# Gated shift mixing and FFN on eight cores: kept weights, nine raw W1 buffers, new column cuts, 4 KB stores

## The chip, the cores and the metric

One Trainium2 chip, all 8 cores, each with a quarter of one batch row (2048 of 8192 tokens). The metric is the device time in microseconds of the slowest core. TensorE (PE) multiplies, VectorE (DVE), ScalarE (ACT) and GpSimd (POOL) work element by element, SyncE (SP) issues most DMAs; GpSimd issues the casting weight loads and ScalarE the DMA transposes.

## What is computed

`LN` is a layer norm without gain, `D` = 1024, nine shifts with 0 among them, `W1` and `W2` of 4096 x 1024 and 1024 x 4096.

```
xn   = LN(x)
v    = xn @ value_W.T                       # 1024 channels
gate = sigmoid(xn @ gate_W.T)               # 9 x 1024 channels
out  = sum over k of roll(v, -shift_k) * gate_k     # shifts 0, +-1, +-4, +-16, +-32
x1   = x + LN(LN(out) * gamma + beta)
y    = LN(x1)
h    = gelu(y @ (W1 + scale * m1).T + b1)   # m1, m2: outer products of 16 token rows of y
o    = h @ (W2 + scale * m2).T + b2
x2   = x1 + LN(o)
```

## The kernel before, in words

**Gate stage.** Channels lie on partitions, tokens on the free axis. The 2048 tokens are two halves, A (y1A, 1168 columns: halo, 1024 tokens, and the extra columns for 16 lookup tokens) and B (y1B, 1088 columns). Each half has 8 channel blocks (`dgi`), each block 10 groups (`kk` 0 is the value, 1 to 9 the gates); so group g runs from 0 to 159, and group 80 is the first of half B. A group is 8 contraction steps (`ko`) by two or three column pieces, into one of two PSUM areas G (`group`, L770 to L786). The ten groups of the first block of half A come in three passes over narrower columns (`first_group`), since tokens arrive piece by piece. In half A a gate's 1041 columns are cut 347 + 347 + 347, the value's 1168 are cut 390 + 390 + 388; in half B two pieces of 512 do.

A weight of a group (128 x 1024 bf16, cast from fp32 by the DMA) lies in a ring of 11 (`wb`), loaded ten groups ahead by GpSimd (`load_w`, L579); half B loads all 80 again. ACT evicts a group: a copy for the value, a sigmoid for a gate (`evict`, L1302), into gate buffers of which each holds a pair of groups, a *unit* (U, 0 to 79, five to a block). DVE multiplies a unit with two shifted views of v and adds both products to acc (`unit`, L939). TensorE may start group g once group g-2 is evicted, and ACT may overwrite a gate buffer once the unit two before is added.

**Between the units.** DVE's program is an order written out by hand. Token tiles of half A go on during half B: `step_a` to `step_e` at the units of `JOB_U` (layer norms and residual; each waits for the tile's loads `load_ca`, L326, from the scratch an_d, and `load_cx`, L349), then ACT scales and issues a DMA transpose into y2T (`y2_turn`). From unit 50 on, after every second unit, `W1_U` sets two blocks of W1 + scale * m1 (`w1_block`, L1013): a raw W1 tile of 512 KB waits in one of three buffers `HX[i % 3]`, and the result goes to w1t. Block i of SyncE's `load_w1` (L385) waits until block i-3 is made, and stands in SyncE's program between the other loads and stores, at fixed groups (L439 to L500): two W1 loads at the third group after a W1 unit starts. SyncE takes its program in order, so a load that waits holds up all behind it; `load_ca(i)` for the tiles 1 to 4 waits for the landing of an earlier transpose (L336).

**Results of the gates.** A block's sums go back to token order: in half A through a 16-bit split and DMA transposes, in half B through TensorE. `store_an` (L316) writes each to an_d in pieces of 512 bytes, so that `load_ca` reads whole rows of 4 KB.

**FFN stage.** Four token blocks of 512. `hidden` (L824) makes 32 groups of h from w1t and y2T; `output` (L855) the results of four token tiles, in two halves `oh`. W2's 32 blocks are made by DVE during the first hidden block (`w2_block`), with buffers by `W2_SEQ`; ACT's gelu waits at the entries of `W2_FREE` before it writes over a raw buffer. `out_stats`, `out_add` and `store_out` end a tile; `output` of tile i waits for `out_add` of tile i-2 (L860). Among them DVE goes on with the steps of later tiles (L1114 to L1134).

Of the kernel before, what the change touches and what calls it, by code (L numbers as in the profile page):

```python
# [13 lines left out]
ADD = AluOpType.add  # L14
# [10 lines left out]
GW = 1041  # L25
# [93 lines left out]
W2_SEQ = [12, 0, 1, 9, 10, 11, 4, 2, 3, 13, 7, 8, 5, 6, 0, 1, 9, 10, 11, 7, 8, 5, 6, 0, 1, 9, 10, 5, 6, 14, 1, 5]  # L119
# [3 lines left out]
W2_FREE = {3: 1, 16: 8, 20: 9, 28: 10}  # L123
# [8 lines left out]
def build_nc():  # L132
# [19 lines left out]
    with contextlib.ExitStack() as outer:  # L152
# [11 lines left out]
        s_x = [sem(f"s_x_{i}") for i in range(4)]  # L164
        s_w = [sem(f"s_w_{i}") for i in range(NW)]
# [41 lines left out]
        s_w1s = [sem(f"s_w1s_{i}") for i in range(3)]  # L207
# [26 lines left out]
        gb = [at(f"gb{i}", 91648 + 8352 * i, [128, 2 * GW], F32) for i in range(2)]  # L234
# [62 lines left out]

        W2BUF = [S[1], S[2], HX[0], HX[1], HX[2], an[0], an[1]] + wq + [hs, HX[3], S[4]]
# [9 lines left out]
        def sync_prog(e):  # L308
# [7 lines left out]
            def store_an(dgi):  # L316
                if dgi < 8:
                    e.wait_ge(s_ai, 2 * dgi + 2)
                else:
                    e.wait_ge(s_te, F["acc", dgi, 1] + 1)  # L320
                e.dma_start(_ap(an_d, (dgi // 8) * 1024 * D + (dgi % 8) * 128,
                                [[D, 128], [128 * D, 8], [1, 128]]),
                            _ap(an[dgi % 2], 0, [[D, 128], [128, 8], [1, 128]])
                            ).then_inc(s_st[dgi % 2], 16)

            def load_ca(i):  # L326
                j = i + 1
                if i == 0:
                    e.wait_ge(s_st[0], 64)
                    e.wait_ge(s_st[1], 64)  # L330
                elif i <= 4:
                    p = j - 2 if i < 4 else 4
                    if p == 0:
                        e.wait_ge(s_tf, F["y2", 0] + 1)
                    else:
                        e.wait_ge(s_yt[p % 2], yt(p))  # L336
# [10 lines left out]
                e.dma_start(S[ca_of(j)][:, :], an_d.ap()[i * 128:(i + 1) * 128, :]).then_inc(s_ca[i % 2], 16)  # L347
# [91 lines left out]
            for g in range(NG):  # L439
# [50 lines left out]
                if g == 153:  # L490
                    load_w1(29)
                    load_w1(30)
                    load_ca(4)
                    load_cx(4)
                    load_w2(3)
                if g == 155:
                    load_w1(31)
                    load_w2(4)
# [54 lines left out]
        def pool_prog(e):  # L553
# [82 lines left out]
            for p in range(NG):  # L636
                if p + 10 < NG:
                    load_w(p + 10)
                if p == 20:
# [64 lines left out]
        def tensor_prog(e):  # L704
# [44 lines left out]
            def early_group(kk, a, b):  # L749
                c0 = 0 if kk == 0 else 32  # L750
                for ko in range(KO):
                    t = e.matmul(G[kk][:, a - c0:b - c0], wb[kk][:, ko * 128:(ko + 1) * 128],
                                 y1A[:, ko * WA + a:ko * WA + b], start=(ko == 0), stop=(ko == KO - 1))
                return t

            def first_group(ps, kk):
                n = 10 * ps + kk
                a, b = V_CUT[ps] if kk == 0 else (32 + G_CUT[ps][0], 32 + G_CUT[ps][1])
                if ps == 0:
                    e.wait_ge(s_w[kk], 16)  # L760
# [4 lines left out]
                for ko in range(KO):  # L765
                    t = e.matmul(G[n % 2][:, 0:b - a], wb[kk][:, ko * 128:(ko + 1) * 128],  # L766
# [3 lines left out]
            def group(g):  # L770
                half, kk = g // 80, g % 10
                src, w = (y1A, WA) if half == 0 else (y1B, WB)
                if kk == 0:
                    chunks = [(0, 390), (390, 390), (780, 388)] if half == 0 else \
                        [(64, 512), (576, 512)]
                elif half == 0:
                    chunks = [(32, 347), (379, 347), (726, 347)]
                else:
                    chunks = [(32, 512), (544, 512)]
                e.wait_ge(s_w[g % NW], 16 * (g // NW + 1))  # L780
                e.wait_ge(s_gev, g + 19)
                for ko in range(KO):
                    for b, (c, n) in enumerate(chunks):
                        t = e.matmul(G[g % 2][:, b * 512:b * 512 + n], wb[g % NW][:, ko * 128:(ko + 1) * 128],  # L784
# [9 lines left out]
            e.wait_ge(s_w[0], 16)  # L794
            early_group(0, 0, 384)
            fill_l1(3)
            e.wait_ge(s_w[1], 16)
# [26 lines left out]
            def hidden(b, mg):  # L824
# [10 lines left out]
                for ko in range(KO):  # L835
                    t = e.matmul(Hp[m % 3][:, :], w1t[:, ko * H + mg * 128:ko * H + (mg + 1) * 128],  # L836
# [60 lines left out]
        def vector_prog(e):  # L897
# [115 lines left out]
            def w1_block(i):  # L1013
# [7 lines left out]
                if ko == 0:  # L1021
                    e.wait_ge(s_e[j % 2], 16 * (j // 2 + 1))
                e.wait_ge(s_w1s[i % 3], 16 * (i // 3 + 1))
                row = HX[3] if j % 2 else S[0]
                c = ko * 16 + 2 * j + 1
                e.scalar_tensor_tensor(w1t[:, ko * H + j * D:ko * H + (j + 1) * D], row[:, :],  # L1026
                                       oddT[:, c:c + 1], HX[i % 3][:, :], MUL, ADD).then_inc(s_w1u, 1)
# [94 lines left out]
            out_stats(0)  # L1122
            step_a(8)
            step_b(8)
            out_add(0)
# [51 lines left out]
        def scalar_prog(e):  # L1177
# [124 lines left out]
            def evict(g):  # L1302
# [3 lines left out]
                if kk == 0:  # L1306
# [3 lines left out]
                    if half == 0:  # L1310
                        e.copy(_ap(vv, 0, [[WB, 128], [390, 2], [1, 390]]),
                               _ap(p, 0, [[1536, 128], [512, 2], [1, 390]]))
                        e.copy(vv[:, 780:1056], p[:, 1024:1300])
                        e.copy(vh[:, dgi * 64:dgi * 64 + 32], p[:, 1268:1300])
                        e.copy(vh[:, dgi * 64 + 32:dgi * 64 + 64], p[:, 1380:1412])
                        e.copy(vl[:, 32:80], p[:, 1300:1348])
                        e.copy(vl[:, 0:32], p[:, 1348:1380])
                        e.copy(vv[:, 1056:1088], p[:, 1380:1412]).then_inc(s_gev, 1)
# [165 lines left out]
```

## Time and profile before

| | |
|---|---|
| median of 3 runs | 1065.4 us (1065.02 to 1068.04) |
| the profiled execution | 1071.18 us |
| its span (slowest core, core 1) | 1069.6 us |
| spans of the cores | 1055.1 to 1069.6 us |
| TensorE busy on core 1 | 1030.7 us (96%) |
| DVE / ACT / POOL busy | 642.6 / 379.8 / 269.9 us |
| DMA moved | 150.19 MB, mean 140 GB/s |

Busy time is from one profiled execution, on its slowest core. A row of the timeline gives the start, the length, engine and line, the operation with its tiles and how often it stands there in a run without a break; a bracket gives idle time of the engine before it and what ended it. A matmul's own length holds its way through the array (some 380 ns for 512 columns), so rates come from start to start.

### The profile page before, as it was taken

What the parts mean: (1) busy time and instruction counts of PE and PEld (TensorE: products, weight loads), DVE (VectorE), ACT (ScalarE), POOL (GpSimd) and SP (SyncE); (2) the same over time, 40 slices, a digit from 0 to 9 for tenths busy, and PEclk for the clock granted to TensorE, in tenths of its full rate; (3) what the DMA queues carried; (4) which work ended last, traced back from release to release, by engine and by line L of the source; (5) the groups of instructions that cost most, each with busy time, mean ns of one, the idle gap of its engine ahead of it and who ended that gap; (6) DMA issues with size and microseconds to landing.
All of it is one profiled execution on the core that took longest, in us unless ns stands there. A gap on an engine that the chain in (4) does not pass through costs nothing.

```text
span 1069.6 us, 15659 instructions; the slowest of 8 cores (1055.1 to 1069.6 us)
## 1 busy us (share of the span) xinstructions
PE 1030.7 (96%) x5464; PEld 530.1 (50%) x5464; DVE 642.6 (60%) x700; ACT 379.8 (36%) x482; POOL 269.9 (25%) x437
## 2 busy tenths in 40 slices
PE   3999999999999999989898999999999999999997
PEld 2566666666664444444343444444444444444444
DVE  3747555755665899695969899665453454320033
ACT  4634444535443453332332344103420243023200
POOL 5333223312211454340523100321320122110010
PEclk9999999999999999999999999999999999999999
DMA  9698999986999789799695769455332234210012
GB/s 213 146 180 138 129 114 148 119 126 96 122 107 186 125 142 182 184 191 220 151 238 159 240 196 342 156 150 185 115 123 79 99 99 119 79 60 21 1 59 79
DMA packets 106765, 150.19 MB, mean 140 GB/s; under 512 B 48120, under 2 KB 64504, under 8 KB 106688
## 3 DMA queue, kind: packets, MB, share of 16 engines
q0 software_dynamic: 23040, 41.95, 29.1%
q1 hardware_dynamic: 41408, 96.74, 28.7%
q10 hardware_dynamic: 42240, 10.49, 8.3%
q8 instruction: 45, 0.74, 0.3%
q14 instruction: 32, 0.26, 0.1%
HBM read 155.36 MB, written 25.26 MB: 169 GB/s over the span
## 4 chain that ended last, share of the span: by engine, by line
PE 73%; DMA 10%; DVE 8%; issue 4%; POOL 3%; ACT 1%; SPq 0%; DVEq 0%; ACTq 0%; POOLq 0%
PE G L784 30%; PE Hp L836 20%; PE Op L864 20%; DMA y2T<-Sb 6%; DMA HX<-w 3%; DVE gb L959 2%; DVE acc L968 1%; PE G L766 1%; DMA xs<-xin 1%; POOL chs L559 1%; POOL chs L570 1%; DVE w1t L1026 1%; DVE bnb L903 1%; POOL chs L563 1%; DVE bnb L904 1%
## 5 line engine op out<-in xcount | busy, mean ns | idle before, releaser
L784 PE MATMUL G<-y1B,wb 128*128 128x512 bf16 x1280 | 280.1, 380 | 9.9 <-ACT gb L1331 7.1
L784 PE MATMUL G<-y1A,wb 128*128 128x347 bf16 (+1 forms) x1680 | 253.7, 313 | 0.0
L836 PE MATMUL Hp<-y2T,w1t 128*128 128x512 bf16 x1024 | 222.5, 379 | 0.0
L864 PE MATMUL Op<-w2t,h 128*128 128x512 bf16 x992 | 214.8, 379 | 0.0
L784 PEld LDWEIGHTS G<-y1A,wb 128*128 128x128 bf16 x1680 | 163.5, 97 | 90.0
L784 PEld LDWEIGHTS G<-y1B,wb 128*128 128x128 bf16 x1280 | 125.1, 98 | 161.2 <-issue 14.7
L959 DVE TENSOR_TENSOR gb<-gb,v 128x2048 f32<-128x2048 f32 x60 | 137.3, 2288 | 85.3 <-ACT gb L1328 73.1
L836 PEld LDWEIGHTS Hp<-y2T,w1t 128*128 128x128 bf16 x1024 | 100.0, 98 | 120.9 <-issue 1.3
L968 DVE TENSOR_TENSOR acc<-acc,gb 128x1024 f32<-128x1024 f32 (+1 forms) x120 | 149.7, 1248 | 16.6 <-DVE gb L959 5.5
L864 PEld LDWEIGHTS Op<-w2t,h 128*128 128x128 bf16 x992 | 97.1, 98 | 117.0
L582 POOL DMA_DIRECT2D wb<-wg x160 | 88.0, 552 | 253.7 <-PE G L784 241.9
L1390 ACT ACTIVATE h<-Hp,b1c 128x512 bf16<-128x512 f32 x128 | 88.0, 687 | 145.2 <-PE Hp L836 145.2
L1331 ACT ACTIVATE gb<-G 128x1024 f32<-128x1024 f32 x72 | 73.6, 1025 | 158.3 <-PE G L784 116.8
L559 POOL TENSOR_SCALAR chs<-chs,cst 128x1 f32<-128x1 f32 (+1 forms) x51 | 43.3, 848 | 269.7 <-DVE chs L907 269.7
L1328 ACT ACTIVATE gb<-G 128x1041 f32<-128x1041 f32 x63 | 65.5, 1040 | 126.5 <-PE G L784 126.5
L1053 DVE TENSOR_TENSOR Op<-Op,S 128x512 f32<-128x512 f32 x30 | 20.9, 696 | 116.8 <-PE Op L864 116.8
L1396 ACT ACTIVATE Op<-Op,ots 128x1024 f32<-128x1024 f32 x15 | 17.7, 1177 | 116.0 <-POOL ots L610 116.0
L559 POOL TENSOR_SCALAR ots<-ots,cst 128x1 f32<-128x1 f32 x16 | 4.7, 296 | 201.2 <-DVE ots L1061 189.3
L1066 DVE TENSOR_TENSOR S<-S,Op 128x1024 f32<-128x1024 f32 x15 | 18.3, 1220 | 51.7 <-ACT Op L1396 47.2
L1263 ACT ACTIVATE Sb<-S,chs 128x1024 bf16<-128x1024 f32 x16 | 19.8, 1236 | 70.2 <-POOL chs L570 70.2
L1005 DVE SCALAR_TENSOR_TENSOR S<-S,chs,S 128x1024 f32<-128x1024 f32 (+1 forms) x17 | 21.8, 1282 | 38.0 <-DMA S<-xo 33.1
L563 POOL TENSOR_TENSOR chs<-chs,cst 128x1 f32<-128x1 f32 (+1 forms) x51 | 40.8, 799 | 7.6
(109 smaller groups left out, 653.4 us busy)
## 6 DMA issues: line engine op xcount, KB each, us to landing
wb<-wg POOLq DMA_DIRECT2D x160, 256.0 KB, 7.8
HX<-w SPq DMA_DIRECT2D x36, 512.0 KB, 8.3
xs<-xin SPq DMA_DIRECT2D x17, 512.0 KB, 7.2
an_d<-an SPq DMA_DIRECT2D x16, 512.0 KB, 5.9
S<-xo SPq DMA_DIRECT2D x16, 512.0 KB, 4.2
S<-an_d SPq DMA_DIRECT2D x16, 512.0 KB, 4.6
x_d<-S SPq DMA_DIRECT2D x16, 512.0 KB, 3.0
S<-x_d SPq DMA_DIRECT2D x16, 512.0 KB, 3.2
```

Of the source, the lines that this page charges most:

```text
L559: e.tensor_scalar(st[0:n, c + 3:c + 4], st[0:n, c + 1:c + 2], cst[0:n, 0:1], None, ADD).then_inc(s_pl, 1)
L563: return e.tensor_tensor(st[0:n, c + 2:c + 3], st[0:n, c + 3:c + 4], cst[0:n, 1:2], POW)
L582: e.dma_start(wb[g % NW][:, :], wg_d.ap()[g % 80, :, :]).then_inc(s_w[g % NW], 16)
L784: t = e.matmul(G[g % 2][:, b * 512:b * 512 + n], wb[g % NW][:, ko * 128:(ko + 1) * 128], src[:, ko * w + c:ko * w + c + n], start=(ko == 0 ...
L836: t = e.matmul(Hp[m % 3][:, :], w1t[:, ko * H + mg * 128:ko * H + (mg + 1) * 128], y2T[b % 2][:, ko * 512:(ko + 1) * 512], start=(ko == 0) ...
L864: t = e.matmul(Op[i % 2][:, oh * 512:(oh + 1) * 512], h[:, ko * 512 + sub * 128:ko * 512 + (sub + 1) * 128], _ap(w2t, oh * 16384 + ko % 8 ...
L959: t = e.tensor_tensor(gp, gp, _ap(vv, 32 - s, [[WB, 128], [2 * s, 2], [1, 1024]]), MUL)
L968: e.tensor_tensor(a[:, 0:w], a[:, 0:w], gt[:, q * GW:q * GW + w], ADD).then_inc(s_add, 1)
L1005: e.scalar_tensor_tensor(cx[0:n, :], ca[0:n, :], st[0:n, 6:7], cx[0:n, :], MUL, ADD).then_inc(s_vd, 1)
L1328: e.activation(_ap(gb[U % 2], c, [[2 * GW, 128], [347, 3], [1, 347]]), _ap(p, 0, [[1536, 128], [512, 3], [1, 347]]), AF.Sigmoid).then_inc( ...
L1331: e.activation(gb[U % 2][:, c:c + 1024], p[:, 0:1024], AF.Sigmoid).then_inc(s_gev, 1)
L1390: e.activation(h[:, mg * 512:(mg + 1) * 512], Hp[m % 3][:, :], AF.Gelu, bias=b1c[:, mg:mg + 1]).then_inc(s_gel, 1)
```

## The change

- The ten weights of the first channel block get buffers of their own (`wk`), loaded once and used in the three first passes and again for groups 80 to 89. The ring serves groups 10 to 79 and 90 to 159; groups 90 to 100 are loaded at program points p = 75 to 85 and not 80 to 90.
- W1: nine raw buffers, the three HX and six (`R`) in the upper part of w1t's own room, five of them over `wk`; w1t is laid out in the order in which its blocks are made, and `hidden` reads it so. Loads 0 to 3 are issued at SyncE's group 71, 4 to 8 at group 91 (waiting for groups 81, 83, .. 89 to end), the others after the W1 unit that frees their buffer. Blocks 20 and up also wait until the block before is written.
- Half A's cuts: gates 352 + 352 + 336 (1040 columns), the value 384 + 384 + 400. A gate is evicted by two sigmoids, of 704 and 336 columns. GW 1041 becomes 1056.
- `store_an` of blocks 8 to 15 (half B) writes whole rows of 4 KB, and `load_ca` of tiles 8 to 15 gathers pieces of 512 bytes.
- W2's buffers 2, 3, 4 are used in that order, `W2_FREE` accordingly; `out_add(0)` stands before `step_a(8)`.

```diff
-GW = 1041
+GW = 1056
...
-W2_SEQ = [12, 0, 1, 9, 10, 11, 4, 2, 3, 13, 7, 8, 5, 6, 0, 1, 9, 10, 11, 7, 8, 5, 6, 0, 1, 9, 10, 5, 6, 14, 1, 5]
+W2_SEQ = [12, 0, 1, 9, 10, 11, 2, 3, 4, 13, 7, 8, 5, 6, 0, 1, 9, 10, 11, 7, 8, 5, 6, 0, 1, 9, 10, 5, 6, 14, 1, 5]
...
-W2_FREE = {3: 1, 16: 8, 20: 9, 28: 10}
+W2_FREE = {3: 1, 16: 7, 20: 8, 24: 9, 28: 10}
+W1_SEQ = [0, 1, 2, 8, 3, 4, 5, 6, 7, 0, 1, 2, 8, 3, 4, 5, 6, 7, 0, 1, 2, 8, 5, 6, 7, 0, 1, 2, 8, 0, 1, 2]
+def w1_prev(i):
+    return [k for k in range(i) if W1_SEQ[k] == W1_SEQ[i]][-1]
+def w1_due(n):
+    return [i for i in range(9, 32) if max(w1_prev(k) for k in range(9, i + 1)) // 2 == n]
+def ring(g):
+    return g - 10 if g < 80 else g - 20
+def slot(g):
+    return (ring(g) + 9) % NW
...
+        wk = [at(f"wk{i}", 40960 + 2048 * i, [128, D], BF16) for i in range(10)]
+        R = [at(f"R{i}", 40960 + 4096 * i, [128, D], F32) for i in range(6)]
...
+        W1BUF = [HX[0], HX[1], HX[2]] + R
...
             def load_w1(i):
-                if i >= 3:
-                    e.wait_ge(s_w1u, i - 2)
-                e.dma_start(HX[i % 3][:, :], w1_d.ap()[i, :, :]).then_inc(s_w1s[i % 3], 16)
+                if 4 <= i < 9:
+                    e.wait_ge(s_gmm, 102 + 2 * (i - 4))
+                elif i >= 9:
+                    e.wait_ge(s_w1u, w1_prev(i) + 1)
+                b = W1_SEQ[i]
+                e.dma_start(W1BUF[b][:, :], w1_d.ap()[i, :, :]).then_inc(s_w1s[b], 16)
...
+                if g == 71:
+                    for i in range(4):
+                        load_w1(i)
                 if g == 85:
                     load_cx(0)
-                    for i in range(3):
+                if g == 91:
+                    for i in range(4, 9):
                         load_w1(i)
...
-                    if g == ug(U) + 2 and U < 75:
-                        load_w1(2 * n + 3)
-                        load_w1(2 * n + 4)
+                    if g == ug(U) + 2 and U <= 75:
+                        for i in w1_due(n):
+                            load_w1(i)
...
             def load_w(g):
-                if g >= NW:
-                    e.wait_ge(s_gmm, g - NW + 21)
-                e.dma_start(wb[g % NW][:, :], wg_d.ap()[g % 80, :, :]).then_inc(s_w[g % NW], 16)
+                if g < 10:
+                    e.dma_start(wk[g][:, :], wg_d.ap()[g, :, :]).then_inc(s_wk[g], 16)
+                    return
+                if 90 <= g <= 100:
+                    e.wait_ge(s_gmm, g + 5)
+                elif g > 10:
+                    e.wait_ge(s_gmm, g + 10)
+                e.dma_start(wb[slot(g)][:, :], wg_d.ap()[g % 80, :, :]).then_inc(s_w[slot(g)], 16)
...
-                    chunks = [(0, 390), (390, 390), (780, 388)] if half == 0 else \
+                    chunks = [(0, 384), (384, 384), (768, 400)] if half == 0 else \
                         [(64, 512), (576, 512)]
                 elif half == 0:
-                    chunks = [(32, 347), (379, 347), (726, 347)]
+                    chunks = [(32, 352), (384, 352), (736, 336)]
...
-                    e.activation(_ap(gb[U % 2], c, [[2 * GW, 128], [347, 3], [1, 347]]),
-                                 _ap(p, 0, [[1536, 128], [512, 3], [1, 347]]), AF.Sigmoid).then_inc(s_gev, 1)
+                    e.activation(_ap(gb[U % 2], c, [[2 * GW, 128], [352, 2], [1, 352]]),
+                                 _ap(p, 0, [[1536, 128], [512, 2], [1, 352]]), AF.Sigmoid)
+                    e.activation(gb[U % 2][:, c + 704:c + 1040], p[:, 1024:1360], AF.Sigmoid).then_inc(s_gev, 1)
...
+                if i >= 20:
+                    e.wait_ge(s_w1u, i - 1)
...
             out_stats(0)
+            out_add(0)
             step_a(8)
             step_b(8)
-            out_add(0)
```

For half B's results, in `store_an` and `load_ca`:

```diff
+                    e.dma_start(_ap(an_d, dgi * 128 * D, [[D, 128], [1, D]]),
+                                an[dgi % 2][:, :]).then_inc(s_st[dgi % 2], 16)
...
+                    e.dma_start(_ap(S[ca_of(j)], 0, [[D, 128], [128, 8], [1, 128]]),
+                                _ap(an_d, 8 * 128 * D + (i - 8) * 128, [[D, 128], [128 * D, 8], [1, 128]])
```

## Rows read from the trace of the kernel before

**Rows 1.** The page's first line.

```profile
span 1069.6 us, 15659 instructions; the slowest of 8 cores (1055.1 to 1069.6 us)
```

**Rows 2.** Spans and granted clock of two cores.

```profile
core 1: 1069.6 us, clock 0.996
...
core 7: 1055.1 us, clock 0.998
```

**Rows 3.** TensorE's timeline on core 1: start, length (us), engine, line, operation.

```profile
27.84 3.19 PE L766 MATMUL G<-y1A,wb 128*128 128x448 bf16 x16
30.87 0.61 PE L717 MATMUL Tb<-id_b,xnb 128*128 128x128 bf16 x8
...
62.99 253.65 PE L784 MATMUL G<-y1A,wb 128*128 128x390 bf16 x1680
316.48 17.43 PE L784 MATMUL G<-y1B,wb 128*128 128x512 bf16 x80
...
469.13 7.07 PE L784 MATMUL G<-y1B,wb 128*128 128x512 bf16 x32 [2.88 <-ACT v L1321]
...
510.30 3.61 PE L784 MATMUL G<-y1B,wb 128*128 128x512 bf16 x16 [2.15 <-ACT gb L1331]
515.72 1.06 PE L727 MATMUL T<-id_f,acc 128*128 128x128 f32 x8 [1.80 <-DVE acc L968]
...
570.13 22.40 PE L784 MATMUL G<-y1B,wb 128*128 128x512 bf16 x96 [4.03 <-ACT gb L1331]
...
594.08 20.88 PE L784 MATMUL G<-y1B,wb 128*128 128x512 bf16 x96 [0.66 <-ACT gb L1331]
...
622.32 0.63 PE L727 MATMUL T<-id_f,acc 128*128 128x128 f32 x4 [1.11 <-DVE acc L968]
...
785.08 55.42 PE L864 MATMUL Op<-w2t,h 128*128 128x512 bf16 x256
840.33 55.42 PE L836 MATMUL Hp<-y2T,w1t 128*128 128x512 bf16 x256
```

**Rows 4.** TensorE's timeline on core 7.

```profile
606.76 0.63 PE L727 MATMUL T<-id_f,acc 128*128 128x128 f32 x4 [0.31 <-DVE acc L968]
...
687.74 27.79 PE L864 MATMUL Op<-w2t,h 128*128 128x512 bf16 x128 [0.94 <-DVE S L1066]
```

**Rows 5.** DVE's waits, 316 to 615 us, core 1, then core 7: total, times, longest.

```profile
DVE w1t L1026 <- DMA HX<-w: 32.3, 4, 11.3
...
DVE w1t L1026 <- DMA HX<-w: 10.1, 4, 5.4
```

**Rows 6.** The chain of waits on core 1: start, length, what.

```profile
408.04 19.74 DMA y2T<-Sb
...
429.05 12.23 DMA HX<-w
```

**Rows 7.** Instruction groups by form on ACT: busy us, mean ns, idle before.

```profile
L1328 ACT ACTIVATE gb<-G 128x1041 f32<-128x1041 f32 x63 | 65.5, 1040 | 126.5 <-PE G L784 126.5
...
L1300 ACT ACTIVATE gb<-G 128x448 f32<-128x448 f32 x9 | 4.9, 542 | 3.7 <-PE G L766 3.7
```

**Rows 8.** Stretch 570 to 573 us, core 1: engines' busy us, then PEclk, DMA share, GB/s.

```profile
570.00:573.00 3.00, 2.87 (x7) 1.02 (x8) 2.72 (x4) 0.91 (x1) 2.29 (x2) 0.50 0.00 0
```

**Rows 9.** DMA queues (share of 16 engines) and DMA issues (KB, us to landing).

```profile
q0 software_dynamic: 23040, 41.95, 29.1%
q1 hardware_dynamic: 41408, 96.74, 28.7%
...
an_d<-an SPq DMA_DIRECT2D x16, 512.0 KB, 5.9
...
S<-an_d SPq DMA_DIRECT2D x16, 512.0 KB, 4.6
```

**Rows 10.** ScalarE's timeline on core 1, the last transpose of the third token block.

```profile
794.94 1.23 ACTq L1276 DMA_TRANSPOSE y2T<-Sb  x1
```

More of the change, by code:

```diff
@@ L164, in build_nc @@
         s_x = [sem(f"s_x_{i}") for i in range(4)]
+        s_wk = [sem(f"s_wk_{i}") for i in range(10)]
         s_w = [sem(f"s_w_{i}") for i in range(NW)]
@@ L206, in build_nc @@
         s_e = [sem(f"s_e_{i}") for i in range(2)]
-        s_w1s = [sem(f"s_w1s_{i}") for i in range(3)]
+        s_w1s = [sem(f"s_w1s_{i}") for i in range(9)]
         s_w1u = sem("s_w1u")
@@ L233, in build_nc @@
         v = [at(f"v{i}", 82944 + 4352 * i, [128, WB], F32) for i in range(2)]
-        gb = [at(f"gb{i}", 91648 + 8352 * i, [128, 2 * GW], F32) for i in range(2)]
+        gb = [at(f"gb{i}", 91648 + 8448 * i, [128, 2 * GW], F32) for i in range(2)]
         wb = [at(f"wb{i}", 108544 + 2048 * i, [128, D], BF16) for i in range(NW)]
@@ L320, in store_an @@
                     e.wait_ge(s_te, F["acc", dgi, 1] + 1)
[L321 to L324, printed above, removed]
+                if dgi < 8:
+                    e.dma_start(_ap(an_d, dgi * 128, [[D, 128], [128 * D, 8], [1, 128]]),
+                                _ap(an[dgi % 2], 0, [[D, 128], [128, 8], [1, 128]])
+                                ).then_inc(s_st[dgi % 2], 16)
+                else:
+                    e.dma_start(_ap(an_d, dgi * 128 * D, [[D, 128], [1, D]]),
+                                an[dgi % 2][:, :]).then_inc(s_st[dgi % 2], 16)
             def load_ca(i):
@@ L346, in load_ca @@
                         e.wait_ge(s_st[1], 128)
-                e.dma_start(S[ca_of(j)][:, :], an_d.ap()[i * 128:(i + 1) * 128, :]).then_inc(s_ca[i % 2], 16)
+                if i < 8:
+                    e.dma_start(S[ca_of(j)][:, :],
+                                an_d.ap()[i * 128:(i + 1) * 128, :]).then_inc(s_ca[i % 2], 16)
+                else:
+                    e.dma_start(_ap(S[ca_of(j)], 0, [[D, 128], [128, 8], [1, 128]]),
+                                _ap(an_d, 8 * 128 * D + (i - 8) * 128, [[D, 128], [128 * D, 8], [1, 128]])
+                                ).then_inc(s_ca[i % 2], 16)
             def load_cx(i):
@@ L636, in pool_prog @@
             for p in range(NG):
-                if p + 10 < NG:
+                if p + 10 < 80 or 100 < p + 10 < NG:
                     load_w(p + 10)
+                if 90 <= p + 15 <= 100:
+                    load_w(p + 15)
                 if p == 20:
@@ L773, in group @@
                 if kk == 0:
-                    chunks = [(0, 390), (390, 390), (780, 388)] if half == 0 else \
+                    chunks = [(0, 384), (384, 384), (768, 400)] if half == 0 else \
                         [(64, 512), (576, 512)]
                 elif half == 0:
-                    chunks = [(32, 347), (379, 347), (726, 347)]
+                    chunks = [(32, 352), (384, 352), (736, 336)]
                 else:
                     chunks = [(32, 512), (544, 512)]
-                e.wait_ge(s_w[g % NW], 16 * (g // NW + 1))
+                kept = 80 <= g < 90
+                wt = wk[kk] if kept else wb[slot(g)]
+                if not kept:
+                    e.wait_ge(s_w[slot(g)], 16 * (ring(g) // NW + 1))
                 e.wait_ge(s_gev, g + 19)
@@ L793, in tensor_prog @@
             e.wait_ge(s_te, F["l1", 2] + 1)
-            e.wait_ge(s_w[0], 16)
+            e.wait_ge(s_wk[0], 16)
             early_group(0, 0, 384)
             fill_l1(3)
-            e.wait_ge(s_w[1], 16)
+            e.wait_ge(s_wk[1], 16)
             early_group(1, 32, 384)
@@ L835, in hidden @@
                 for ko in range(KO):
-                    t = e.matmul(Hp[m % 3][:, :], w1t[:, ko * H + mg * 128:ko * H + (mg + 1) * 128],
+                    t = e.matmul(Hp[m % 3][:, :], _ap(w1t, (mg // 8 * 8 + ko) * D + mg % 8 * 128, [[32 * D, 128], [1, 128]]),
                                  y2T[b % 2][:, ko * 512:(ko + 1) * 512], start=(ko == 0), stop=(ko == KO - 1))
@@ L1022, in w1_block @@
                     e.wait_ge(s_e[j % 2], 16 * (j // 2 + 1))
-                e.wait_ge(s_w1s[i % 3], 16 * (i // 3 + 1))
+                if i >= 20:
+                    e.wait_ge(s_w1u, i - 1)
+                b = W1_SEQ[i]
+                e.wait_ge(s_w1s[b], 16 * W1_SEQ[:i + 1].count(b))
                 row = HX[3] if j % 2 else S[0]
                 c = ko * 16 + 2 * j + 1
-                e.scalar_tensor_tensor(w1t[:, ko * H + j * D:ko * H + (j + 1) * D], row[:, :],
-                                       oddT[:, c:c + 1], HX[i % 3][:, :], MUL, ADD).then_inc(s_w1u, 1)
+                e.scalar_tensor_tensor(w1t[:, i * D:(i + 1) * D], row[:, :],
+                                       oddT[:, c:c + 1], W1BUF[b][:, :], MUL, ADD).then_inc(s_w1u, 1)
             def w2_block(i):
```

27 lines of the change are left out of this document (12 added, 15 removed).

## The prediction

> **What bounds the kernel now.** I began with the page's first line and the spans of the cores. The profiled execution spans 1069.6 us on core 1 and took 1071.18 us, so 1.58 us lie outside the span; core 7 ran the same program in 1055.1 us [rows 1, 2]. The reader should see the 14.5 us between two cores with equal work: no engine's total explains them, only waits can.
>
> Next, TensorE's timeline on core 1 [rows 3]. From 62.99 us (group 10) its rows follow each other with hardly a hole until 469.13; there begin the idle times in brackets: 2.88, 2.15, 1.80, 4.03, 0.66 and 1.11 us, 12.63 us together. They are charged to ACT evictions and to DVE additions. After 622.32 there is none. Core 7 has two in the same range, 0.31 us and 0.94 us [rows 4]. So TensorE's work is the floor, and the waits of the second gate half (316 to 615 us) set how far a core lies above it.
>
> Why do they arise? What DVE waited for [rows 5]: on core 1, 32.3 us for transfers of raw W1 in four waits, the longest 11.3 us; on core 7 10.1 us, the longest 5.4 us, and there TensorE never stood. DVE thus hides a delay of 5.4 us and not 11.3. The chain of waits names what delayed the transfer [rows 6]: from 408.04 the DMA transpose into y2T takes 19.7 us, SyncE issues nothing meanwhile since its next loads wait for it, and only at 429.05 starts the W1 load that DVE awaits, 12.2 us more. Three raw buffers hold one and a half turns of W1 work (two blocks each), too little for these 33 us.
>
> **The cut of the columns.** Two stretches of aligned 512-column matmuls start 55.25 us apart for 256 of them, 785.08 to 840.33 [rows 3]: 215.8 ns each, against 512/2.4 = 213.3 ns, so 2.5 ns on top. In the first pass 16 matmuls of 448 columns, also from multiples of 16, take 30.87 - 27.84 = 3.03 us, 189.4 ns each against 186.7: 2.7 ns on top [rows 3]. So the law is columns/2.4 + 2.5 ns. The first gate half from group 10 has 63 gate groups of 8 x 1041 columns and 7 value groups of 8 x 1168, 590,072 in 1680 matmuls: 245.86 + 4.20 = 250.06 us. The rows have 316.48 - 62.99 = 253.49 us. These 3.43 us lie over the law only here, and here alone two of three pieces start at a column that is no multiple of 16 (379, 726, 390, 780): 3.1 ns for each of 1120 matmuls. No row separates the start from the odd count, but the new cut makes both multiples of 16. It has 1040 columns in a gate group, 504 fewer in all: another 0.21 us. Bounds: 0.21 us if the excess has another cause, 3.64 us if all of it goes. I take 3.64, since both stretches that obey the law are aligned ones. It comes off every core, since TensorE stands nowhere in this half.
>
> Against this stands the Trainium skill, "TensorE: Matmul & The Clock Gate", section "Wait — 56ns, not 53.3ns?": start to start is N/2.4 GHz plus about 2.5 ns, whatever the columns' place. By that rule the cut would save 0.21 us and the sum below be 3.43 us higher; the trace agrees with it at 512 and 448 columns and not in the first half.
>
> ScalarE pays: a gate's sigmoid in the first half becomes two instructions. From 1040 ns for 1041 columns and 542 ns for 448 the fixed share of one is some 0.17 us [rows 7]; 63 of them are 10.6 us of ACT. A group takes TensorE 3.6 us, and its eviction must end only before the group after next: 1.2 us fits, I cost it at nothing. Were that cover gone it would be up to 10.6 us, and the eviction would show as TensorE's releaser.
>
> **W1: nine raw buffers, order of making.** The first four loads move ahead in SyncE's queue, past one gate-result store and the first residual load; five more follow before the first block is used. Then each turn loads what will be needed some seven blocks later, instead of one to three. Seven blocks are three and a half turns of two units, 13.8 us each (four groups of 16 matmuls at 215.8 ns), 48 us: more than the 33 us of [rows 6]. The four W1 waits of DVE go, and with them those of TensorE. Of 12.63 us I leave 0.31 us, what core 7 shows at the same place [rows 4]: 12.32 us gained on core 1. After the 4.03 us wait the granted clock is 0.50 for the stretch 570 to 573 [rows 8], its 1.2 GHz level, after TensorE had stood idle; the 96 matmuls from 570.13 take 22.40 us against 20.88 for the 96 from 594.08 [rows 3]: 1.52 us more, gained too. Bounds of this term: from nothing (another wait steps in) to 13.8 us. What is late next: the residual and gate-result loads, which still stand behind the transposes in SyncE's queue. In [rows 5] they cause no wait on either core, so their units come late enough.
>
> New waits. Loads 4 to 8 wait for groups 81 to 89, the last of which ends near 351 us (316.48 plus ten groups of 3.45). Behind them in SyncE's queue is the store of the small lookup rows, which needs group 96, near 375 us: nothing is held up. Blocks 20 and up wait for DVE's own previous write: a tenth of a microsecond each at most, 12 times, beside DVE's slack. The new layout of w1t changes addresses only.
>
> **Kept weights.** Ten of 160 weight loads go, and GpSimd issues those of groups 90 to 100 five groups earlier at the same distance in time. The cast queue's share is 29.1% of 16 engines' span for 160 loads, 1.95 us each: 19.5 us of DMA time free near 280 to 350 us. A 0.52 MB load on SyncE's queue costs 28.7% of 1069.6 us by 0.52/96.74, 1.66 us [rows 9]; the nine early W1 loads need 15 us of it. TensorE waited for no weights before, so: nothing.
>
> **4 KB stores.** Eight stores of 512-byte pieces become contiguous, and eight loads in the output stage become gathers of such pieces. Before, the store in pieces lands in 5.9 us and the whole-row load in 4.6 (medians) [rows 9]; those are the near bounds, some 1.3 us later per load. Cover: the last transpose of the third token block is issued at 794.94 [rows 10] and TensorE takes that block up at 840.33. Nothing.
>
> **out_add(0) earlier.** On core 7 TensorE waits 0.94 us at 687.74 for this addition [rows 4], which in the old order stands behind two steps of a later token tile. Core 1 has no such wait, since it comes there late; with its W1 waits gone it would inherit one. So the edit keeps 0.94 us out of core 1 and takes it off core 7. W2's new buffer order only relaxes two ScalarE waits that never bind: nothing.
>
> **Sum.** 1071.18 - 3.64 - 12.32 - 1.52 = **1053.7 us**. Check from core 7: 1055.1 + 1.58 - 3.64 - 0.94 = 1052.1. The median of the runs shown, 1065.4, lies 5.8 us under the profiled execution; I read that as shorter stalls without the profiler, over the same floor. As the forecast sits at the floor, I compare it with the median directly: 11.7 us faster.
>
> **Rivals.** (a) The excess of the first half is not the starts, as the page's rule has it: 1053.7 + 3.4 = 1057.1 us. For it: no row isolates the cause. Against it: two aligned stretches obey the law.
> (b) Another wait takes W1's place in the second gate half: SyncE's queue still stands behind 20 us transposes, and residual loads come next. Half of 13.8 us would stay: 1060.6 us. For it: the transposes are untouched. Against it: DVE waited for those loads nowhere there.
> (c) The change doesn't do what it says: without the profiler the excess over the floor was something else and stays, and the columns don't matter: 1065 us.
> (d) Slower: the gathers. If a load of 1024 pieces of 512 bytes took the 19.7 us of the element-wise transpose in [rows 6], each of four in a token block came 15.1 us later, 60.4 us against the 45.4 us of cover (840.33 - 794.94), twice: 30 us, 1083.7 us. It decides once a gather takes over 4.6 + 45.4/4 = 16 us, and turns the sign near 18 us. Against it: a store of the same pieces landed in 5.9 us under more DMA load.
>
> **How the numbers follow.** Forecast 0.64, (a) 0.13, (b) 0.13, (c) 0.05, (d) 0.05. The range reaches from 1051.5 us (core 7's sum, a little under) over (a) to (b)'s 1060.5; outside lie (c), (d) and the tails of (b) and the forecast, about 0.19. About 0.3%, 3.2 us, is what a measurement of this kernel can tell from no change: the forecast, (a) and (b) are faster, 0.90; (c) is same, 0.05; (d) slower, 0.05.
>
> **What would show it.** The stretch from the first 1680 matmuls of the first half to the first of the second: 249.9 us if the starts were it, 253.3 if not. DVE's waits for raw W1: gone, and no TensorE wait over 0.5 us between 316 and 615 us on most cores; the clock at 1.0 throughout. Spans of all cores within some 2 us. Wrong if DVE waits for residual or gate-result loads instead, if TensorE waits for ACT in the first half, or if blocks one to three start late behind y2T.

## The result, and the profile after

The changed kernel takes 1058.1 us (median of 4 runs) where the kernel before takes 1066.7 (4 runs beside it). The ratio is 0.9887, with a 95% interval of 0.9846 to 0.9929, so the change is faster by about 1.1%. The forecast of 1053.7 us was 4.4 us too low; its range holds the result. As a gain, 11.7 us were forecast and the medians lie 8.6 us apart. Single executions of most kernels here came out far longer, with one die at a lower clock; the ratios and what is called "the runs that count" leave them out, so a median can stand higher than its ratio says.

The profiled execution took 1055.44 us, 1.7 us over the forecast, which had been worked out from a profiled execution too. Its spans, by core (us and mean granted clock):

```profile
core 0: 1053.9 us, clock 0.997
core 1: 1052.5 us, clock 0.999
...
core 6: 1049.5 us, clock 0.998
core 7: 1052.8 us, clock 0.999
```

The spread of 14.5 us between the cores [rows 2] has shrunk to 4.4. TensorE's timeline on core 0, with the same columns as [rows 3]:

```profile
62.77 250.01 PE L837 MATMUL G<-y1A,wb 128*128 128x384 bf16 x1680
312.62 17.43 PE L837 MATMUL G<-y1B,wk 128*128 128x512 bf16 x80
...
377.57 20.88 PE L837 MATMUL G<-y1B,wb 128*128 128x512 bf16 x96 [0.18 <-ACT gb L1388]
...
434.57 34.70 PE L837 MATMUL G<-y1B,wb 128*128 128x512 bf16 x160
...
603.63 0.63 PE L777 MATMUL T<-id_f,acc 128*128 128x128 f32 x4 [0.30 <-DVE acc L1021]
```

The first row against the second: the 1680 matmuls take 312.62 - 62.77 = 249.85 us, 3.64 less than before. Between 313 and 600 us only a wait of 0.18 us is left. Core 1, which had 11.5 us of waits there before, now waits for this in all, from 60 us to the end (total, times, longest):

```profile
PE Op L917 <- DVE S L1122: 3.1, 1, 3.1
PE T L777 <- DVE acc L1021: 0.3, 1, 0.3
PE G L837 <- ACT gb L1388: 0.2, 1, 0.2
```

What DVE waited for from 316 to 615 us on core 0 (total, times, longest), its three longest rows; raw W1 is in no row of the whole answer:

```profile
DVE gb L1012 <- ACT gb L1388: 28.2, 19, 5.5
DVE acc L1021 <- DVE gb L1012: 5.9, 32, 0.5
DVE gb L1012 <- ACT gb L1386: 1.9, 1, 1.9
```

DVE now waits for gates that TensorE has yet to make, which is how it should stand behind the bound engine. ACT's two sigmoids of a gate in half A, by form (busy us, mean ns, idle before):

```profile
L1384 ACT ACTIVATE gb<-G 128x704 f32<-128x704 f32 x63 | 47.7, 758 | 120.2 <-PE G L837 119.0 <-DVE acc L1021 1.2
...
L1386 ACT ACTIVATE gb<-G 128x336 f32<-128x336 f32 x63 | 28.0, 445 | 0.0
```

They take 1.20 us against 1.04 [rows 7], and nobody waits for them in that half. What is left stands in the output stage, TensorE's timeline on core 7:

```profile
656.02 41.60 PE L917 MATMUL Op<-w2t,h 128*128 128x512 bf16 x192
700.25 13.97 PE L917 MATMUL Op<-w2t,h 128*128 128x512 bf16 x64 [2.63 <-DVE S L1122]
```

The wait of 0.94 us at 687.74 [rows 4] is gone, and 64 matmuls later stands one of 2.63 us for the *second* `out_add`. By core it is 2.1, 3.1, 0.4, 1.9, 0.9, 2.6, 0.6 and 2.6 us, 1.8 in the mean. Before, five cores waited for the *first* addition, 2.8, 0, 0.9, 0, 0.7, 1.0, 0 and 0.9 us from core 0 to 7, 0.8 in the mean. The longest of these, in the timeline of core 0 before:

```profile
693.39 29.15 PE L864 MATMUL Op<-w2t,h 128*128 128x512 bf16 x128 [2.79 <-DVE S L1066]
```

Cores 1 and 7 alone did not show how common and how long this wait was. On core 7 before, the chain into it held the load of gate results for `step_a(8)`, which then stood ahead of the addition:

```profile
677.47 3.65 DMA S<-an_d
```

The chain of waits on core 7 after the change tells where its 2.63 us come from (start, length, what; the longest pieces):

```profile
640.08 9.13 DMA an<-w
649.30 1.29 DVE w2t L1097
650.66 5.51 DMA an<-w
656.26 1.21 DVE w2t L1097
...
696.77 0.34 POOL ots L613
697.53 1.19 ACT Op L1453
698.88 1.23 DVE S L1122
700.25 1.89 PE Op L917 x8
```

Two W2 loads, of 9.1 and 5.5 us, lead into the last W2 block, and from its end an unbroken chain of token steps leads to the addition. I call *the end of the W2 chain* the end of the last W2 block after the first hidden matmul: 57.1 us in the mean over the cores before, 59.3 us after, though DVE has the same work there. Its waits for W2 on core 7 between 596 and 660 us:

```profile
DVE w2t L1097 <- DMA an<-w: 4.2, 4, 1.9
...
DVE w2t L1097 <- DMA S<-w: 0.5, 1, 0.5
DVE w2t L1097 <- DMA wq<-w: 0.5, 2, 0.3
```

Before, the same core waited 2.2 us there. On core 0 the wait, 2.09 us, was also followed by a stretch at the lower clock, 1.2 GHz (columns as in [rows 8]); on core 1, after 3.13 us, the granted clock stayed at 1.00 from 700 to 706 us:

```profile
700.00:703.00 3.00, 3.00 (x8) 1.03 (x7) 1.57 (x2) 0.00 (x0) 0.00 (x0) 0.50 0.89 236
```

### The profile page after: what moved, and what is told of

Read it like the earlier page. It is cut to its first block, busy times and chain, and to the rows that moved or that the text cites. A ratio compares the mean times of both kernels' runs of the same rounds, so it can differ in the third digit from the quotient of the medians.

```text
span 1053.9 us, 15704 instructions; the slowest of 8 cores (1049.5 to 1053.9 us)
## 1 busy us (share of the span) xinstructions
PE 1026.9 (97%) x5464; PEld 531.3 (50%) x5464; DVE 644.1 (61%) x700; ACT 384.0 (36%) x545; POOL 253.2 (24%) x427
## 4 chain that ended last, share of the span: by engine, by line
PE 85%; DMA 5%; DVE 5%; issue 2%; ACT 2%; POOL 1%; SPq 0%; DVEq 0%; ACTq 0%; POOLq 0%
PE G L837 49%; PE Op L917 17%; PE Hp L889 16%; DMA S<-w 2%; PE G L816 1%; DMA xs<-xin 1%; DMA S<-an_d 1%; DMA wq<-w 1%; DMA an_d<-an 1%; DVE w2t L1097 1%; PE T L777 1%; DVE bnb L956 1%; DVE bnb L957 1%; DVE gb L981 1%; PE G L802 0%
## 5 line engine op out<-in xcount | busy, mean ns | idle before, releaser
L837 PE MATMUL G<-y1A,wb 128*128 128x352 bf16 (+1 forms) x1680 | 250.0, 312 | 0.0
L837 PE MATMUL G<-y1B,wb 128*128 128x512 bf16 x1120 | 243.4, 379 | 0.2 <-ACT gb L1388 0.2
L837 PEld LDWEIGHTS G<-y1B,wb 128*128 128x128 bf16 x1120 | 109.4, 98 | 130.8 <-issue 0.9
L630 POOL DMA_DIRECT2D wb<-wg x140 | 77.0, 551 | 279.3 <-PE G L837 268.9
L602 POOL TENSOR_SCALAR chs<-chs,cst 128x1 f32<-128x1 f32 (+1 forms) x51 | 37.3, 731 | 242.6 <-DVE chs L960 242.6
L1384 ACT ACTIVATE gb<-G 128x704 f32<-128x704 f32 x63 | 47.7, 758 | 120.2 <-PE G L837 119.0
L606 POOL TENSOR_TENSOR chs<-chs,cst 128x1 f32<-128x1 f32 (+1 forms) x51 | 38.2, 750 | 7.6
```

Source lines behind the costliest of these rows:

```text
L602: e.tensor_scalar(st[0:n, c + 3:c + 4], st[0:n, c + 1:c + 2], cst[0:n, 0:1], None, ADD).then_inc(s_pl, 1)
L606: return e.tensor_tensor(st[0:n, c + 2:c + 3], st[0:n, c + 3:c + 4], cst[0:n, 1:2], POW)
L630: e.dma_start(wb[slot(g)][:, :], wg_d.ap()[g % 80, :, :]).then_inc(s_w[slot(g)], 16)
L837: t = e.matmul(G[g % 2][:, b * 512:b * 512 + n], wt[:, ko * 128:(ko + 1) * 128], src[:, ko * w + c:ko * w + c + n], start=(ko == 0), stop= ...
L1384: e.activation(_ap(gb[U % 2], c, [[2 * GW, 128], [352, 2], [1, 352]]), _ap(p, 0, [[1536, 128], [512, 2], [1, 352]]), AF.Sigmoid)
```

## The experiments

Runs of one group shared a chip, and chips differ: the kernel before had medians of 1074.9, 1078.0 and 1076.5 us in the three groups below, 1066.7 above. I therefore read the steps from the traces first, and times against runs of the same chip. "Wait in the output stage" is TensorE's idle time there as a mean over eight cores, "W2 end" the end of the W2 chain as defined above.

### The cut undone

```diff
-                    chunks = [(32, 352), (384, 352), (736, 336)]
+                    chunks = [(32, 347), (379, 347), (726, 347)]
```

with the value's cut and the single sigmoid of before.

> The change with the old column cut of half A (347 + 347 + 347 and 390 + 390 + 388, one sigmoid). Theory (starts off a multiple of 16 columns cost about 3 ns each): the stretch of the 1680 matmuls of half A from group 10 on goes from the changed kernel's 249.9 us back to 253.5 us, and every core's span grows by 3.6 us, so some 1058 us for the slowest core where the changed kernel has 1053.9 us. Rival (the saving in half A came from something else, such as fewer DMAs beside it): the stretch stays near 250 us and the time within 1 us.

Measured: 1062.4 us (6 runs, 1061.8 to 1063.8), 0.9884 of the kernel before (0.9834 to 0.9935). TensorE's timeline on core 0:

```profile
63.03 253.65 PE L837 MATMUL G<-y1A,wb 128*128 128x390 bf16 x1680
316.73 3.62 PE L837 MATMUL G<-y1B,wk 128*128 128x512 bf16 x16
```

253.70 us against 249.85 (253.49 and 253.70 on the eight cores, against 249.85 to 250.07), and the waits for raw W1 stay away. So it is the cut, and not the fewer DMAs, that gave the 3.6 us. This chip did not run the changed kernel, so the total isn't compared to it.

### Where the pieces start, and how long they are

```diff
+                    chunks = [None, [(32, 352), (384, 352), (736, 336)],
+                              [(32, 352), (385, 352), (737, 336)],
+                              [(32, 352), (386, 352), (738, 336)],
+                              [(32, 352), (392, 352), (744, 336)],
+                              [(32, 351), (384, 351), (736, 335)],
+                              [(33, 352), (385, 352), (737, 336)],
+                              [(32, 344), (384, 344), (736, 328)]][g // 10]
```

> The changed kernel, with another place or length of the column pieces of the gates in each channel block of half A (the results of blocks 2 to 7 are thereby not the reference's): block 1 as changed (starts 32, 384, 736; 352, 352, 336 columns); block 2 the second and third start 1 later; block 3 2 later; block 4 8 later; block 5 aligned starts with odd lengths 351, 351, 335; block 6 all three starts 1 later; block 7 aligned starts with lengths 344, 344, 328, multiples of 8. Theory (it is the start): per matmul start to start columns/2.4 + 2.5 ns in blocks 1, 5 and 7; in blocks 2 and 3 and 4 the second and third piece 3 ns more, in block 6 all three. Rival (it is the odd length): block 5 and 7 are 3 ns over the law and blocks 2, 3, 4, 6 on it.

Measured from the starts of single matmuls in the trace, the 216 of a block's nine gates, core 5 (cores 0 and 7 agree to 0.003 us but for block 7 of core 0); the law is columns/2.4 + 2.5 ns each:

```
block  starts          columns        us      over the law
1      32  384  736    352 352 336    31.740   0.00
2      32  385  737    352 352 336    31.983   0.24
3      32  386  738    352 352 336    31.863   0.12
4      32  392  744    352 352 336    31.740   0.00
5      32  384  736    351 351 335    31.740   0.09
6      33  385  737    352 352 336    32.228   0.49
7      32  384  736    344 344 328    31.020   0.00
before 32  379  726    347 347 347    32.219   0.45
```

Both theories were partly wrong. The start is the larger part: one column late on two pieces costs 0.24/144 = 1.7 ns per such matmul, two columns late 0.9 ns, eight late nothing, and one late on all three 2.3 ns for each of 216. In block 6 the first piece, late for the first time, adds another 0.245 us over block 2, 3.4 ns for each of its 72, so the cost per matmul is not one constant. An odd length costs too, but only what the next even length would: 0.09 us is one more column on each. So multiples of 8 do as well as multiples of 16; four columns late was not tried. The cut of before has both faults: 0.09 us of its 0.45 are odd lengths, and the other 0.36 us, 2.5 ns for each of 144, go with its starts at 379 and 726, 3 and 6 columns past a multiple of 8, places that the probe did not try one by one.

### Three raw buffers for W1

```diff
-W1_SEQ = [0, 1, 2, 8, 3, 4, 5, 6, 7, 0, 1, 2, 8, 3, 4, 5, 6, 7, 0, 1, 2, 8, 5, 6, 7, 0, 1, 2, 8, 0, 1, 2]
+W1_SEQ = [i % 3 for i in range(32)]
```

with the loads at their places of before and W2's buffer order that goes with them; the rest as changed.

> The change with raw W1 in the three HX buffers alone, its loads at their old places in SyncE's queue. Theory (the waits of the second gate half came from raw W1 tiles landing late): DVE's waits for raw W1 come back, 10 to 32 us on a core with single waits of 5 to 11 us, TensorE's idle time between 312 and 600 us is back at 2 to 12 us on several cores, and the slowest core is 5 to 12 us slower than the changed kernel's 1053.9 us. Rival (the kept weights, ten casting loads fewer near 280 to 350 us, took the waits away): DVE waits for W1 less than 5 us in all, and the time stays within 1.5 us.

Measured: 1070.7 us (12 runs; 1069.6 for the nine that count), 0.9946 of the kernel before (0.9905 to 0.9986), and 7 to 9 us above the two other complete kernels of this group. DVE's waits for raw W1 on core 2 and on core 6, 312 to 615 us:

```profile
DVE w1t L1079 <- DMA HX<-w: 32.4, 6, 11.2
...
DVE w1t L1079 <- DMA HX<-w: 9.6, 4, 4.8
```

and TensorE's longest wait on core 2 with the row behind it:

```profile
567.38 23.09 PE L834 MATMUL G<-y1B,wb 128*128 128x512 bf16 x96 [7.95 <-ACT gb L1385]
```

Seven cores lose 7.1 to 11.5 us between 63 us and the first hidden matmul; core 6, whose longest wait for W1 is 4.8 us, loses 0.2 and spans 1051.0 us. The theory stands: with the kept weights still there the waits came back, so it was W1's buffers that took them away, together with the earlier places of the loads, which this run puts back too. Some 5 us of delay is what DVE hides.

### The kept weights undone

```diff
 def ring(g):
-    return g - 10 if g < 80 else g - 20
+    return g - 10
...
-                kept = 80 <= g < 90
+                kept = False
```

> The change with the ten weights of groups 80 to 89 loaded again into the ring at the old distance (the kept copies serve the first passes alone). Theory (the kept weights free DMA time that nothing waited for): TensorE has no new wait between 63 and 600 us, DVE none for raw W1 over 1 us, the time within 1.5 us of the changed kernel's. Rival (the nine early W1 loads need the room that the ten weight loads left): waits for raw W1 or for weights near 320 to 360 us, or DMA transposes of half A landing late, 2 us or more slower.

Measured: the two runs that count took 1058.6 and 1059.0 us, too few for an interval. Seven cores have no new wait. On core 1 the same early W1 loads meet the ten weight loads; its ACT waits between 282 and 330 us and TensorE's between 60 and 700:

```profile
ACT an L1279 <- DMA tpu<-spu: 8.2, 2, 4.9
```

```profile
PE G L833 <- ACT v L1373: 3.6, 1, 3.6
```

A weight load issued there between 282 and 314 us landed after 10 to 17 us; on core 1 of the changed kernel those issued from 294 to 313 us landed after 3.4 to 4.3. From the first group of half B to the first hidden matmul this core took 290.0 us against 284.3, since the clock fell too, to a granted mean of 0.62 of full speed from 325 to 328 us. So the rival has something: the early W1 loads and the ten weight loads share time, and this can reach TensorE. It is one core of one execution; in the nine profiles with both the kept weights and the nine buffers (the changed kernel, its repeat and seven variants) TensorE waited 0.21 us at most on any core between 64 us and the first hidden matmul. How often it happens without the kept weights stays open.

### The stores undone

```diff
-                if dgi < 8:
+                if True:
...
-                if i < 8:
+                if True:
```

with the addresses of before.

> The change with half B's results stored in pieces of 512 bytes and loaded in whole rows, as before. Theory: both directions are hidden, the time stays within 1 us of the changed kernel's; the loads of tiles 8 to 15 land 1 us earlier or so, the stores of half B 1 us or more later. Rival (the pieces of 512 bytes cost shared DMA time in half B): transposes into y2T take longer there, and TensorE's wait near 697 us changes by over 1 us.

Measured: 1059.4 us (4 runs; 1058.2 for the three that count), 0.9833 of the kernel before (0.9801 to 0.9864). No DVE wait for raw W1, no TensorE wait between 63 and 600 us over 0.2 us. DMA issues on the profiled core, KB and us to landing, first this kernel, then the changed one:

```profile
an_d<-an SPq DMA_DIRECT2D x16, 512.0 KB, 9.4
S<-an_d SPq DMA_DIRECT2D x16, 512.0 KB, 4.8
```

```profile
an_d<-an SPq DMA_DIRECT2D x16, 512.0 KB, 8.2
...
S<-an_d SPq DMA_DIRECT2D x16, 512.0 KB, 5.7
```

Both directions are hidden. The wait in the output stage is 3.1 us, against the changed kernel's 1.8 and 3.5 in its two profiles, so whether the stores touch it can't be told.

### The first out_add put back

```diff
             out_stats(0)
-            out_add(0)
             step_a(8)
             step_b(8)
+            out_add(0)
```

> The change with the first out_add at its old place, behind steps a and b of tile 8. Theory (the wait near 697 us follows from the end of the W2 chain, and the early out_add only moved it): TensorE waits near 684 us for the first out_add, 1 to 4 us, and not or little more near 697; in sum what the changed kernel waits, or up to 1 us more, so the time within 1.5 us. Rival (the early out_add made the later wait): the sum of both waits falls below 1 us on all cores and the time by 1.5 us or more.

Measured: 1061.3 us (6 runs), 0.9859 of the kernel before (0.9833 to 0.9884). TensorE's timeline on core 6:

```profile
655.51 27.79 PE L917 MATMUL Op<-w2t,h 128*128 128x512 bf16 x128
689.01 29.14 PE L917 MATMUL Op<-w2t,h 128*128 128x512 bf16 x128 [5.71 <-DVE S L1122]
```

The wait stands again at the first addition, 1.3 to 5.7 us on the cores, 4.3 in the mean, with nothing at the second; the W2 end is 60.2 us. So the move does not cause the wait. With the chain this late it seems to shorten it (1.8 and 3.5 us in the changed kernel's profiles, at W2 ends of 59.3 and 59.8); in time the two orders were not compared on one chip.

### Half the bytes of the late W2 loads

```diff
+                if i >= 18:
+                    e.dma_start(W2BUF[b][:, 0:512], w2_d.ap()[i, :, 0:512]).then_inc(s_w2s[b], 16)
+                    return
```

> The changed kernel with the W2 loads 18 to 31 reading only half of their columns (so the second half of these W2 blocks is not W2's). Theory (DVE's W2 chain ends late since the transfers of eight cores at once do not keep up): DVE no longer waits for W2, the chain ends 55 to 56 us after the first hidden matmul and not 58 to 60.5, TensorE's wait near 697 us is below 0.5 us on all cores, the slowest core 1.5 to 3 us faster than the changed kernel. Rival (the chain is late for DVE's own work or the queue's order): the wait keeps its 0.4 to 3 us.

This kernel leaves out the second half of the columns of 14 raw W2 blocks, so its result is not the reference's; it serves to price the transfers.

Measured: 1052.3 and 1053.1 us in the two runs that count, 0.9775 of the kernel before (0.9737 to 0.9813). The spans:

```profile
core 4: 1050.7 us, clock 0.998
...
core 7: 1049.7 us, clock 0.999
```

These two are the longest and the shortest. The W2 end is 54.7 us, and no core waits in the output stage. What is left on core 4, in full:

```profile
PE T L780 <- DVE acc L1024: 0.3, 1, 0.3
PE G L840 <- ACT gb L1391: 0.2, 1, 0.2
```

The waits thus came from W2's transfers. Over the cores, the slowest of the last twelve landed after 8.7 to 10.1 us before, 10.4 to 12.9 us in the changed kernel, and 8.2 us at most here. The 1052.3 us are also the floor that the forecast's check from core 7 gave, 1052.1.

### Steps of the next tile in DVE's W2 waits

```diff
-            for i in range(21, 32):
+            for i in range(21, 29):
                 load_w2(i)
             load_ca(5)
+            for i in range(29, 32):
+                load_w2(i)
```

and `step_a(6)`, `step_b(6)` before W2 blocks 30 and 31.

> The change with the load of gate results for tile 5 issued before the last three W2 loads, and DVE's steps a and b of that tile made before the W2 blocks 30 and 31, into time in which DVE waits for W2. Theory (the TensorE wait of 0.4 to 3.1 us near 697 to 700 us, for the second out_add, comes from a DVE chain that ends late because its W2 blocks waited for transfers): the wait drops below 0.5 us on all cores, spans 1049 to 1051.5 us, the slowest core 1.5 to 3 us faster than the changed kernel. Rival (the earlier place of the first out_add, or the gathers, made it late): the wait near 697 us stays between 0.4 and 3 us, time within 1 us.

Measured: 1060.4 us (6 runs), 0.9865 of the kernel before (0.9814 to 0.9915), spans 1050.1 to 1058.4; the wait in the output stage is 0.9 to 5.9 us, 3.6 in the mean. A miss. The load moved ahead delays the W2 loads behind it, and the two steps delay blocks 30 and 31, for which SyncE holds the next tile's load: DVE's first step of tile 7 then waits 1.7 to 5.3 us on the eight cores. Here idle time that waited for transfers could not be filled with work that needs one more transfer.

### Another order of the W2 loads

```diff
-            for i in range(6, 13):
+            for i in (6, 7, 10, 11, 12, 8, 9, 14, 15):
                 load_w2(i)
             store_an(15)
-            for i in range(13, 21):
+            for i in (16, 17, 18, 13, 19, 20):
                 load_w2(i)
```

It rests on two stretches of the changed kernel, core 7 (length, busy times of PE, PEld, DVE, ACT and POOL, granted clock, DMA share, GB/s):

```profile
597.00:606.00 9.00, 8.69 (x42) 3.78 (x41) 8.03 (x7) 4.96 (x6) 0.00 (x0) 1.00 0.18 59
...
618.00:645.00 27.00, 27.00 (x124) 11.71 (x123) 25.11 (x25) 11.38 (x16) 2.40 (x6) 1.00 0.92 288
```

While SyncE's queue stands behind load 8, DMA is 18% busy; from 618 us, after the store's landing, it is 92% busy.

> The changed kernel with SyncE's W2 loads in another order: 10, 11 and 12 ahead of 8 and 9, 14 and 15 ahead of the last store of gate results, 16 to 18 ahead of 13, which waits for that store to land. DVE's order is untouched. Theory (the W2 chain starves since five loads stand behind two waits of SyncE's queue and are then sent in one bunch, 21 us after the first hidden matmul): the loads spread over time in which the queue stood, the chain ends 55 to 57.5 us after the first hidden matmul, TensorE's wait near 697 us is below 0.5 us on nearly all cores, spans 1049.5 to 1051.5 us, 2 to 6 us faster than the changed kernel on the same chip. Rival (the memory that eight cores share is the limit over the whole stretch): the landings only grow longer earlier, the chain ends at 58 us or later and the time stays within 1 us.

> The changed kernel unaltered, on the same chip as the run above. Theory: slowest core 1053 to 1058 us with TensorE's wait near 697 us of 0.3 to 4 us on its cores, DVE's W2 chain ending 58 to 62 us after the first hidden matmul, no DVE wait for raw W1; 1.1 to 1.7% faster than the kernel before. Rival (the first profiled execution was a lucky one): waits between 316 and 600 us on some cores.

Measured on one chip: 1055.0 us (median of 6; 1054.2 for the five that count) against 1057.8 for the changed kernel (6, all of which count), 0.9814 (0.9770 to 0.9858) and 0.9843 (0.9808 to 0.9878) of the kernel before. The five took 1053.0 to 1056.1 us, the six 1055.5 to 1060.0. The W2 end goes from 59.8 to 58.3 us, the wait in the output stage from 3.5 to 0.96 us in the mean, and the medians of the runs that count lie 3.6 us apart. It is the fastest complete kernel of the study; five of the changed kernel's six runs are slower than each of these five, though the two intervals against the kernel before overlap. The theory is met only in part: the chain of 55 to 57.5 us came on three cores (56.6, 56.7, 57.2), and six waits were over the 0.5 us that nearly all cores were to stay under, up to 1.9. Spreading the loads helps; the last ones are issued as DVE frees their buffers, 9 us from landing on the late cores, and the order can't reach those. Why W2's transfers land later after the change stays open. One idea is that the eight cores now load at the same moment: their first hidden matmuls, each counted from its own core's start, lie within 2.1 us of each other, and lay 14.9 us apart before. It fits only in part, for with three W1 buffers they lie 15.1 us apart again, W2's buffers are used in the old order, and the W2 end is still 58.3 us, between 57.1 and 59.3. The new order of W2's buffers was not undone by itself either.

## Why the prediction was right, and where not

**The bound.** Right. TensorE's work was the floor, and the waits of half B set most of the distance to it: with nine buffers they are gone on all eight cores, and with three back on seven. The output stage was the rest, 2.8 us on core 0 before, and was not read on more than two cores.

**The cut.** The size was right, 3.64 us forecast and measured. Its cause was half understood: the starts make most of it, odd lengths the rest, and a multiple of 8 is enough. The even 3.1 ns for each of two matmuls in three was an average over these causes, and no constant of the chip. The Trainium skill's rule ("TensorE: Matmul & The Clock Gate", "Wait — 56ns, not 53.3ns?") gives the gap from the number of columns alone. The trace agrees in the probe's block 1, 31.740 us for 216 matmuls, and not in the cut of before, 32.219; rival (a), which took the rule to hold at any start, is excluded.

**W1.** Right in mechanism and size, with buffers and earlier loads taken together: 11.5 us of TensorE's waits before 600 us on core 1 became 0.2, and DVE's 32.3 us nothing. The residual loads did not take their place, so rival (b) as I priced it fell.

**Kept weights, stores.** "Nothing" was right for the stores as far as the runs tell: no wait in the gate stage comes or goes with them, and what they do in the output stage is less than that wait's scatter. For the weights TensorE had indeed waited for none before; but beside the early W1 loads the run with ten more weight loads cost one core of eight a wait of 3.6 us, so the two parts of the change are not independent as the sum had them.

**The step that failed** is the one on `out_add(0)`, "the edit keeps 0.94 us out of core 1 and takes it off core 7", and with it the output stage, which the sum leaves at nothing on core 1. The wait for the first addition is gone, but the second brings one of 0.4 to 3.1 us, and on core 0 a dip of the clock. The stage was costed from cores 1 and 7; five of the eight cores waited in it before, one for 2.8 us. What the step left out is DVE's chain of W2 blocks: its last block had some 9 us of slack against the second half of the first output tile, and so looked safe, but behind it the token steps run without a break into the additions. On the core with the least wait after the change, 0.4 us, the W2 end is 57.7 us, and on the one with 2.63 us in the timeline above it is 60.5. The mean went from 57.1 to 59.3 us, where there was next to no room left, and the mean wait from 0.8 to 1.8 us. The run with half the W2 bytes takes the waits away and gives 1052.3 us, beside the 1052.1 of the check from core 7. Of the 4.4 us between forecast and median, 1.7 us show already in the profiled execution; the rest is of the size of this wait's scatter: in the second profile of the changed kernel it reaches 5.7 us on one core, and the slowest of eight cores counts. The sign that the spans of all cores would lie within some 2 us failed for the same reason: they lie within 4.4.

**The median.** That the median of before lay 5.8 us under its profiled execution was read as shorter stalls without the profiler. The runs do not bear this out: the profiled execution of the changed kernel was the fastest of its four runs, in its repeat the slowest of six, and the kernel before took 1065.0 to 1081.1 us in the runs that count of the four groups. These waits vary from run to run and from chip to chip, and the changed kernel keeps some of them, so comparing the floor directly with the median of before was too kind.

## What to carry to other kernels

Before a stage is costed at nothing, read it on every core and not on two, and ask how much slack its chain has to its last deadline and not only to its first: here a chain with some 9 us to the first output had next to none to the additions. When a change takes away the waits that set cores apart, the stage behind sets the time. Deep buffers pay when a queue that works in order stands behind slow transfers; one core of the run without the kept weights shows that the early loads can also get in the way of others. In such a queue look for a load that is ready and stands behind one that isn't: moving eight W2 loads ahead of the waits before them gave 3.6 us between medians on one chip. Put the starts of TensorE's column pieces on multiples of 8 and keep their lengths even.

## What the runs showed of the hardware

A moving operand that starts one bf16 column off a multiple of 8 costs 1.7 to 2.3 ns in the mean per matmul of 336 to 352 columns, two columns off 0.9 ns, eight none, and an odd length (351, 335) took as long as the next even one. In this kernel DVE hides a delay of some 5 us per W1 turn (4.8 us on core 6 of the three-buffer run: no wait of TensorE; 11.2 us on core 2: 7.95 us).
